# One-hot marks as six fp32 comparisons, interleaved with VectorE's adds, in a two-layer graph kernel

### Which function is being tuned?

```python
h = relu(layernorm(x));  Wh = h @ W
score = Wh[src] @ a1 + ((h[src] * cos(theta[type]) + c_r) @ W_r) @ a2 + Wh[dst] @ a3
e = exp(-leaky_relu(score, 0.2))
x = x + elu(segment_sum(e * Wh[dst], src) / segment_sum(e, src))
h = relu(layernorm(x))
x = x + segment_sum(relu((h @ weight[r8])[type8, src] + bias), dst)
```

### What does the change do?

The marks of a group of sums were one VectorE instruction over six blocks (128x768, bf16 inputs and output). They are now six comparisons of 128 columns, of an fp32 iota with one fp32 number per partition, with bf16 output. The order of VectorE's step changes: four comparisons are issued first, then the register loads that give the windows of the adds, then the first add, the fifth comparison, the second add, the sixth comparison and the third add. The adds still wait for one another. The wait for the relative numbers of group k+2 now stands ahead of the adds of group k-3. The marks of the scatter groups (L1074), and all that is done without marks beside it, stay as they were.

```diff
--- before.py
+++ after.py
@@ -1143,14 +1143,18 @@
             dve.wait_ge(tables, 32 * (1 + PARTS))
             dve.wait_ge(recs_out, 16 * PARTS)
 
-            def one_hot(i, k):
+            def await_marks(i, k):
 
                 g = i * KT + k
                 dve.wait_ge(b_rel, g + 1)
                 since(dve, b_onew, g + 1 - HO)
-                v.tensor_tensor(one_b[:, k % HO, :, :], iota_cb[:, :].unsqueeze(1).to_broadcast([P, CB, P]),
-                                rel_b[:, k % 2, :, :].rearrange("p b q -> p (b q)").unsqueeze(2).to_broadcast([P, CB, P]),
-                                ALU.is_equal).then_inc(b_one, 1)
+
+            def one_hot(i, k, blocks):
+
+                for c in blocks:
+                    last = v.tensor_scalar(one_b[:, k % HO, c, :], iota_c[:, :], rel_b[:, k % 2, c // QB, c % QB:c % QB + 1],
+                                           None, ALU.is_equal)
+                return last
 
             def score(i, k):
 
@@ -1176,33 +1180,52 @@
                 since(dve, b_onew, g - 1)
                 v.tensor_scalar(cap_b[:, p, :], wg_b[:, p, :], TOP, None, ALU.min).then_inc(b_cap, 1)
 
-            def add_sums(i, k):
-
-                g = i * KT + k
-                w = entries(ENG.DVE, "s", 1, g * GS, GS, NW - 1)
-                dve.wait_ge(b_sum, g + 1)
-                since(dve, b_added, g)
-                for b in range(GB):
-                    here = acc[:, ds(w[b], 1), :].rearrange("p o c -> p (o c)")
-                    add = v.tensor_tensor(here, here, bank[7][:, b * ACC:(b + 1) * ACC], ALU.add)
-                    if b < GB - 1:
-                        link(add)
-                    else:
-                        add.then_inc(b_added, 1)
+            def windows_of(i, k):
+
+                return entries(ENG.DVE, "s", 1, (i * KT + k) * GS, GS, NW - 1)
+
+            def add_block(w, b):
+
+                here = acc[:, ds(w[b], 1), :].rearrange("p o c -> p (o c)")
+                return v.tensor_tensor(here, here, bank[7][:, b * ACC:(b + 1) * ACC], ALU.add)
 
             def steps_of(i, ks=range(KT), beside=True):
 
                 records = beside and not (isinstance(i, int) and not 0 <= i < BOTH - 1)
                 steps.turn(i, 4 * KT + (3 * HA if records else 0), 1 if beside else BOTH + 1)
+                def place(k, d):
+                    return i + (k + d) // KT, (k + d) % KT
+
+                def valid(k, d, end=SUMS):
+                    return not isinstance(i, int) or 0 <= i * KT + k + d < end
+
                 for k in ks:
-                    for d, make in ((ADD, add_sums), (MARK, one_hot), (CAP, cap), (0, score)):
-                        to, slot = i + (k + d) // KT, (k + d) % KT
-                        if isinstance(i, int):
-                            due = 0 <= to * KT + slot < (BESIDE if make is one_hot else SUMS)
-                        else:
-                            due = beside or make is not one_hot
-                        if due:
-                            make(to, slot)
+                    adding = valid(k, ADD)
+                    marking = valid(k, MARK, BESIDE) and (beside or isinstance(i, int))
+                    if marking:
+                        await_marks(*place(k, MARK))
+                        one_hot(*place(k, MARK), range(0, CB - 2))
+                    if adding:
+                        to, slot = place(k, ADD)
+                        g = to * KT + slot
+                        w = windows_of(to, slot)
+                        dve.wait_ge(b_sum, g + 1)
+                        since(dve, b_added, g)
+                        added = steps.put(add_block(w, 0))
+                    if marking:
+                        one_hot(*place(k, MARK), range(CB - 2, CB - 1))
+                    if adding:
+                        steps.after(added)
+                        added = steps.put(add_block(w, 1))
+                    if marking:
+                        one_hot(*place(k, MARK), range(CB - 1, CB)).then_inc(b_one, 1)
+                    if adding:
+                        steps.after(added)
+                        add_block(w, 2).then_inc(b_added, 1)
+                    if valid(k, CAP):
+                        cap(*place(k, CAP))
+                    if valid(k, 0):
+                        score(*place(k, 0))
                     if records and k % 2 == 0:
                         mark_records(ALONE + 1 + i, k // 2)
```

### What did one profiled run look like?

How to read it: one execution, slowest core, us unless ns; L and a number is a source line. 1 busy time by engine, 2 the same in 40 slices (tenths; PEclk the granted TensorE clock), 3 DMA queues, 4 the chain that set the end, 5 groups by cost and what they waited for, 6 DMA issues and landing times.

```text
span 2732.3 us, 62766 instructions
## 1 busy us (share of the span) xinstructions
PE 1787.6 (65%) x13921; PEld 1491.5 (55%) x13922; DVE 1685.8 (62%) x6702; ACT 955.0 (35%) x2685; POOL 1968.3 (72%) x2127
## 2 busy tenths in 40 slices
PE   2777654438888888888788577555555555555554
PEld 2555433327777777667677433555555555555554
DVE  6754451118777777777677675556565565565654
ACT  1622212217767777677788675000000000000000
POOL 0777777777777777777899611777777777777774
PEclk8865656559999999999999888777777777777766
DMA  3022222225444444443333345222222222222225
GB/s 88 20 57 66 52 63 53 54 68 133 115 114 116 117 117 112 112 123 104 88 107 105 91 182 212 55 55 54 55 55 54 55 54 54 55 55 54 55 54 80
DMA packets 397064, 226.26 MB, mean 83 GB/s; under 512 B 276854, under 2 KB 362896, under 8 KB 396970
## 3 DMA queue, kind: packets, MB, share of 16 engines
q1 hardware_dynamic: 344490, 119.28, 18.9%
q0 software_dynamic: 52480, 105.88, 14.1%
HBM read 140.75 MB, written 87.57 MB: 84 GB/s over the span
## 4 chain that ended last, share of the span: by engine, by line
PE 27%; issue 23%; DVE 19%; POOL 14%; DMA 6%; DVEq 4%; ACT 4%; SPq 2%; ACTq 0%; POOLq 0%
PE bank L1507 26%; POOL rows_d L750 12%; DMA rows_d<-area,idx_a 5%; DVE xs L1289 5%; DVE onehots L1162 4%; DVE area L1187 3%; ACT onehots L1425 3%; DVE onehots L1281 3%; DVEq L420 2%; POOL work L763 1%; DVEq L1187 1%; DVE cap_b L1177 1%; DVE sc_b L1168 1%; SPq L575 1%; PE bank L1668 1%
## 5 line engine op out<-in xcount | busy, mean ns | idle before, releaser
L750 POOL DMA_INDIRECT rows_d<-area,idx_a x832 | 917.3, 1103 | 261.8 <-issue 251.7
L801 POOL DMA_INDIRECT area<-msg_d,rec_c x808 | 763.8, 945 | 355.5 <-issue 348.2
L1507 PE MATMUL bank<-area,onehots 128*128 128x128 f32 x3232 | 574.5, 355 | 460.1 <-DVE onehots L1281 232.2
L1507 PEld LDWEIGHTS bank<-area,onehots 128*128 128x128 f32 x3232 | 545.8, 265 | 489.4 <-issue 485.3
L1507 PE MATMUL bank<-table,work 128*128 x5736 | 564.8, 229 | 35.2 <-issue 30.4
L1507 PEld LDWEIGHTS bank<-table,work 128*128 128x128 bf16 x5736 | 435.0, 99 | 160.5 <-issue 63.2
L1289 DVE TENSOR_TENSOR xs<-xs,bank 128x256 f32 x808 | 338.0, 418 | 225.7 <-PE bank L1507 109.9
L1425 ACT ACTIVATE onehots<-work,cap_b 128x128 f32<-128x128 bf16 x1080 | 334.8, 392 | 103.9 <-DVE cap_b L1177 98.6
L1507 PE MATMUL bank<-xs,onehots 128*128 128x130 f32 x2160 | 296.3, 289 | 101.0 <-DVE area L1187 100.4
L1281 DVE TENSOR_SCALAR onehots<-table,rel_c 128x256 f32<-128x256 f32 x808 | 248.5, 368 | 145.8 <-PE bank L1507 140.0
L1507 PEld LDWEIGHTS bank<-xs,onehots 128*128 128x128 f32 x2160 | 265.7, 197 | 117.1 <-issue 96.8
(11 more groups left out here) (217 smaller groups left out, 1589.1 us busy)
## 6 DMA issues: line engine op xcount, KB each, us to landing
xs<-rows_d SPq DMA_DIRECT2D x540, 132.0 KB
msg_d<-area SPq DMA_DIRECT2D x49, 512.0 KB, 2.6
rec_a<-rec_d SPq DMA_DIRECT2D x832, 2.5 KB
rows_d<-area,idx_a POOLq DMA_INDIRECT x832
rec_c<-rec_d SPq DMA_DIRECT2D x808, 2.5 KB
area<-msg_d,rec_c POOLq DMA_INDIRECT x808
out_x<-xs SPq DMA_DIRECT2D x1, 3072.0 KB
xs<-in_x SPq DMA_DIRECT2D x6, 448.0 KB, 6.4
```

The costliest lines, as they stand in the source:

```text
L750: nc.gpsimd.indirect_dma_start(out=rows_d[0:E + (PARTS - 1) * TAIL, :], out_offset=bass.IndirectOffsetOnAxis(ap=idx_a[:, j, c:c + 1], axis=0),
L801: nc.gpsimd.indirect_dma_start(out=msg_c[:, g, j, :], out_offset=None, in_=msg_d[:, :], in_offset=bass.IndirectOffsetOnAxis(ap=rec_c[:, g, ...
L1507: return t_.matmul(o, l, r, start=start, stop=stop)
```

### What were the times without the change?

| | |
|---|---|
| median of 3 runs | 2736.56 us (2733.67 to 2737.91) |
| the profiled execution | 2734.13 us |
| its span in the profile | 2732.3 us |
| busy over the span | PE 65%, DVE 62%, ACT 35%, POOL 72% |
| marks of the sums (L1151), 128x768 bf16 | x120, mean 954 ns, from 612 to 1293 us |
| busy in 600 to 1320 us | PE 583.14, DVE 546.45, ACT 504.24, POOL 571.43 of 720 us |
| granted TensorE clock in 600 to 1320 us | 0.95 of full speed |

### Faster or slower?

Change in run time: -1.7%.

The changed kernel takes 2689.31 us (median, 2684.96 to 2692.66) against 2735.42 us before: ratio 0.983, 95% interval 0.9813 to 0.9847, 46 us less. The profiled execution took 2684.96 us, span 2683.1 us.

A forecast was written before the change was run, and what follows sets the result against it. GpSimd's issue of scatters was taken to bound the kernel while sums and scatters run side by side. 55 us of shorter scatters less 3 us for PE gave about -52 us: 2684 us, range 2666 to 2708.

The forecast's parts named there:

- GpSimd's issue sets the pace, and its excess over 0.97 us is the price: Sums beside scatters: GpSimd's scatter issue bounds; between 750 and 1250 us scatters exceed 0.97 us each by 69 us.
- bf16 marking: Scatters meeting a bf16 marking take 1.66 to 1.79 us instead of 0.97; six fp32 comparisons should leave GpSimd alone.
- The size, 0.49 us per mark and 55 us in all: Excess split by the markings' busy time: changed one owns 42 us, 0.49 for each of 85; 113 groups give 55 us.
- VectorE must follow: VectorE's chain per scatter group, now 11.8 us with 0.5 us of waiting, falls to near 10.2, below GpSimd's new 10.9.
- PE's later sums, 3 us: PE waits for adds, which end about 0.2 us later in VectorE's step; 3 us is taken off the gain.
- GpSimd's gaps: Gaps between scatters, 103.0 us between 750 and 1250 us, are the constant 0.30 us of GpSimd's own issue.

### Why was the prediction right, and which of its steps were not?

**The main cause.** GpSimd's issue of the scatters sets the pace of the kernel before while sums and scatters run side by side, and the change shortens it. A scatter that starts while VectorE runs a comparison of two SBUF tiles is held until that instruction is nearly over. The six comparisons hardly hold it, and the marks that are left as they were meet it at cheaper moments. From the first scatter to the last GpSimd's busy and idle time fell from 917.3 + 261.8 to 848.3 + 279.2 us, 51.6 us less; the profiled spans differ by 49.2 us and the medians by 46 us. Both parts of the change are needed. The new order alone (with the old single instruction) gave 28.5 us (ratio 0.9892). The six comparisons alone (in the old place behind the adds) cost 35 us (ratio 1.0126), as VectorE could not follow. Both together gave 46 us (ratio 0.983).

**GpSimd's issue sets the pace, and its excess over 0.97 us is the price: right for the kernel before.** Each kernel's time moved with the scatters' busy plus idle time: -1.9 us where the time did not change (the single instruction reading fp32), -29.5 us for the order alone (-28.5 in time), -51.6 for the change (-46). For the six comparisons alone it was +23.3, of +28.6 between the profiled spans and +35 between the medians; the rest of that loss was not traced.

**"bf16 marking" as what holds it: wrong in its reading, without effect on the sum.** The prediction inferred from the fp32 comparisons of the last stage, which leave GpSimd at 0.94 us, that fp32 frees it. Those comparisons differ from the marks in type and in form, and it is the form. The single instruction held the scatters at a mean of 1.17 us with bf16 as with fp32 input; the six comparisons left them at 1.02 to 1.03 us with either. The single instruction reads two SBUF tiles, the comparisons one tile and a number per partition. A 5.37 us instruction without input and adds that read one SBUF tile and PSUM left the scatters at 0.97 us, so neither length nor the operation is what holds them. The Trainium skill states this rule in "SBUF — State Buffer", section "Who interferes with whom": a VectorE instruction with two inputs in SBUF contends with a GpSimd instruction that reads SBUF, and whichever comes second waits for the other's end. By that rule a scatter that reads its list of rows from SBUF waits for the mark's end, and the trace agrees: a scatter that began 0.14 us after the start of a mark of 0.95 us took 1.66 us, one that began 0.51 us after it 1.30 us. It agrees in this direction only: a mark that began 0.15 us into a scatter kept its 1.22 us. The same section reports a probe in which tensor_tensor did not stall a DMA; here it did, and the measurement decides.

**The size, 0.49 us per mark and 55 us in all: the split was wrong, and the total too small.** The prediction divided the excess of 69 us, read between 750 and 1250 us, between the two kinds of marks by their busy time, and took the second kind as unchanged. Paired one by one, in the 450 us from 750 us on, the marks of the sums held the scatters 28.5 us (0.37 each) and the marks of the scatter groups 32.1 us (0.84 each). Over the whole run the marks of the sums held them 46.8 us, 8 less than the 55 predicted. The marks of the scatter groups that run beside the sums were not changed, yet their hold fell from 46.1 to 22.3 us, as they now meet the scatters at other moments of their cadence (37.4 us with the new order alone, 23.4 with the six comparisons alone). With 1.6 us more elsewhere, scatters became 69.0 us shorter. The step that failed is taking the hold as a fixed price of each mark: it follows what is left of the mark when the scatter starts, so VectorE's order changes it. That is how the order alone saves 28.5 us without a gap on GpSimd before or after (0.30 us each).

**VectorE must follow, at 10.2 us per group of eight scatters against GpSimd's 10.9: right but for one wait, and that wait turns the order round.** Four comparisons took 0.87 us with the register loads behind them, and the idle time ahead of the adds fell from 66.3 to 1.1 us between 750 and 1200 us. A turn of the loop, four such groups, takes 44.5 us in the mean, 11.1 us per group; without the 3.0 us in which VectorE stands still once in every turn it would be (44.5 - 3.0) / 4 = 10.4 us. GpSimd itself needs 8 x (1.02 + 0.30) = 10.6 us. So in the changed kernel VectorE, with its wait, sets the pace in this stage, where the prediction had GpSimd.

**That wait of 3.0 us was missed, and it takes back a part.** Some 12 us after it GpSimd has a gap of 1.8 to 2.5 us in place of 0.3: idle time before scatters rose by 17.4 us, where the prediction had it unchanged. The six comparisons make the loop longer, from 319 to 359 records of the trace per turn, and instruction packets of 8 KB come in every turn: 117 in the run in place of 55, and 29 between 700 and 950 us in place of none. The profile does not name the engine that they serve; VectorE's is the only program that differs. The six comparisons alone had the wait too, and about 31 of the 35 us that they cost are this wait (an estimate). Moved by 64 instructions, the same loop waited 4.2 us instead of 3.0 and the kernel lost 20 us more by the ratios (0.9905 against 0.983): the wait lies on the path. The Trainium skill, "Runtime: NRT & Kernel Launch", section "Instruction fetch mechanics", says that a taken branch to a target outside the instructions on hand forces a fetch before execution goes on; the trace agrees, as the wait stands at the first instruction of each turn. Whether it is the length of the loop that brings the packets was not tested apart from the comparisons. That the wait would vanish if the loop began elsewhere was tried once, 64 instructions on, and did not happen. How fast the kernel would be without it was not measured.

**PE's later sums, 3 us: not seen.** PE's waits for the adds in the window from 750 to 1200 us were 66.9 us before and 64.8 us after.

**The sum was right by luck.** Its terms were 55 us of shorter scatters, nothing for GpSimd's gaps and 3 us for PE: 52 us. The measured ones were 69.0 and 17.4 us, 51.6 us together. The hold of the changed marks was put 8 us too high, the fall of the other marks' hold (24 us) and the wait of VectorE (17 us) were left out, and these errors nearly cancel. That is why the forecast of 2684 us lies 5 us from the measured 2689 us.

### What carries over to other kernels?

Where GpSimd issues indirect DMAs back to back, look for VectorE instructions that read two SBUF tiles beside them: comparisons with one number per partition in their place left GpSimd nearly alone here, in fp32 and in bf16. The price of such a hold is not fixed: it follows what is left of VectorE's instruction when the DMA starts, so a change of order can change it (here from 0.37 to 0.21 us for the same mark, with the order alone). Splitting one instruction into six pays only if the time is found elsewhere in VectorE's step (here behind register loads and between dependent adds). In a loop it is worth looking at the instruction packets and at the idle time of the loop's first instruction after the change: here a wait of 3 us per turn came with the split, and for the split alone it was most of the loss.

### What did the runs show of the hardware?

- A comparison of two SBUF tiles (inputs broadcast), 128x768, took 0.95 us with bf16 input and with fp32 input alike. An indirect DMA of GpSimd that started with more than 0.12 us of it left ended 0.84 to 0.85 us after it, where an undisturbed one takes 0.97 us in all. A comparison of 128x1024 that started 0.15 us into such a DMA was not held, nor was the DMA.
- Comparisons of 128 columns with one number per partition started 0.2 us apart and hardly held a DMA (at most 0.07 us in the changed kernel), with fp32 (mean 303 ns) and bf16 input (272 ns).
- A memset of 5.37 us, and adds of one SBUF tile and one PSUM bank (0.29 us), left the indirect DMAs beside them at 0.97 us.
- A loop of VectorE grown from 319 to 359 records per turn went from 55 to 117 instruction packets in the run, about five more in each of its 13 turns, and waited 2.9 to 3.2 us at the head of a turn; the same loop 64 instructions further on waited 4.0 to 4.3 us.
